# Another order of the blocks on every engine in both stacks of a two-stack attention kernel

**Trace summary.** How to read it: one execution, slowest core, us unless ns; L and a number is a source line. 1 busy time by engine, 2 the same in 40 slices (tenths; PEclk the granted TensorE clock), 3 DMA queues, 4 the chain that set the end, 5 groups by cost and what they waited for, 6 DMA issues and landing times. The chain is left out here.

```text
span 869.8 us, 37010 instructions; the slowest of 8 cores (861.9 to 869.8 us)
## 1 busy us (share of the span) xinstructions
PE 781.2 (90%) x14890; PEld 552.1 (63%) x14890; DVE 682.4 (78%) x1249; ACT 638.5 (73%) x1331; POOL 667.5 (77%) x1031
## 2 busy tenths in 40 slices
PE   5799999999899999999889977989989999999987
PEld 2367677677677776767664234667666676666764
DVE  5689899899799999989745056868878888888863
ACT  4588888888788888788745725766778867887664
POOL 4899899899799999998512038878888888888860
PEclk9999999999999999999999998999999999999999
DMA  8744444535525435322107002223524335242220
GB/s 242 222 141 119 111 132 123 142 89 154 153 52 160 143 94 161 91 78 58 51 2 226 19 1 50 73 75 96 155 75 126 91 99 156 76 125 75 72 54 11
DMA packets 56059, 90.72 MB, mean 104 GB/s; under 512 B 10064, under 2 KB 17232, under 8 KB 55888
## 3 DMA queue, kind: packets, MB, share of 16 engines
q1 hardware_dynamic: 55888, 88.34, 36.3%
HBM read 34.63 MB, written 9.63 MB: 51 GB/s over the span
## 5 line engine op out<-in xcount | busy, mean ns | idle before, releaser
L1304 POOL TENSOR_TENSOR rot<-t 128x512 f32<-128x512 f32 x168 | 213.2, 1274 | 27.8 <-DVE t L1106 24.1
L1343 POOL TENSOR_TENSOR qkn<-rot,rn 128x512 f32<-128x512 f32 x168 | 173.7, 1044 | 2.4 <-POOL rn L1325 0.2
L1105 DVE TENSOR_TENSOR t<-duo,table 128x512 f32<-128x512 f32 x168 | 115.4, 687 | 30.4 <-ACT sq L883 16.1
L883 ACT ACTIVATE sq<-duo 128x512 f32<-128x512 f32 x168 | 100.7, 600 | 45.7 <-PE duo L569 45.6
L1106 DVE TENSOR_TENSOR t<-duo,table 128x512 f32<-128x512 f32 x168 | 114.3, 680 | 0.0
L567 PE MATMUL duo<-w_pair,in_hi 128*128 128x512 f16 x252 | 99.9, 396 | 14.4 <-DVE t L1106 10.0
L601 PE MATMUL duo<-ident,qkn 128*128 128x128 f32 x672 | 106.5, 282 | 3.7 <-POOL qkn L1343 2.5
L1350 POOL TENSOR_TENSOR prob<-prob,smax 128x512 f32<-128x512 f32 x84 | 86.6, 1043 | 24.3 <-DVE smax L1125 24.0
L1112 DVE TENSOR_REDUCE n<-sq 128x16 f32<-128x1024 f32 x84 | 101.8, 1212 | 0.7
L568 PE MATMUL duo<-w_pair,in_hi 128*128 128x512 f16 x252 | 99.5, 395 | 0.0
L569 PE MATMUL duo<-w_pair,in_lo 128*128 128x512 f16 x252 | 99.3, 394 | 0.0
(11 more groups left out here) (162 smaller groups left out, 1638.9 us busy)
## 6 DMA issues: line engine op xcount, KB each, us to landing
arena<-arena SPq DMA_DIRECT2D x252, 128.0 KB
arena<-arena SPq DMA_DIRECT2D x168, 64.0 KB
w_stage<-in_wqkv SPq DMA_DIRECT2D x36, 256.0 KB, 5.1
w_split<-w_pair SPq DMA_DIRECT2D x36, 256.0 KB, 3.7
w_pair<-w_split SPq DMA_DIRECT2D x36, 256.0 KB, 3.8
lw<-in_layer_w SPq DMA_DIRECT2D x24, 256.0 KB, 3.5
lw<-in_layer_w SPq DMA_DIRECT2D x24, 170.5 KB, 3.4
lw<-in_layer_w SPq DMA_DIRECT2D x12, 192.0 KB, 4.5
```

Source lines behind the costliest of these rows:

```text
L883: act.activation(sq[:, c, :], proj[c % 2][:, :], ACT.Square).then_inc(act_sq, 1)
L1105: dve.tensor_tensor(t1[:, b, :].rearrange("p (h d) -> p h d", d=DH), src, cos, ALU.mult)
L1304: pool.tensor_tensor(rot[:, c, :], t1[:, c % 2, :], t2[:, c % 2, :], ALU.add).then_inc(pool_add, 1)
L1343: pool.tensor_tensor(qkn[:, c, :].rearrange("p (h d) -> p h d", d=DH), rot[:, c, :].rearrange("p (h d) -> p h d", d=DH), rn[:, c, :].unsqu ...
```

**Old kernel.**

| what | value |
|---|---|
| time, median of 3 runs | 873.37 us (870.98 to 890.79) |
| profiled execution, its own time | 871.6 us |
| span of its slowest core | 869.8 us |
| PE busy | 781.2 us (90%) |
| DVE busy | 682.4 us (78%) |
| ACT busy | 638.5 us (73%) |
| POOL busy | 667.5 us (77%) |

**Task.**

```python
x = x + 0.5 * ffn_ref(layernorm(x), ...)        # stack of DEPTH = 6 layers
x = x + attn_ref(layernorm(x), Wq, Wk, Wv, Wo)  # sigmoid attention, whole sequence
x = x + 0.5 * ffn_ref(layernorm(x), ...)        # the same stack again

for i in range(DEPTH):                          # one stack
    x = attn_layer(shift_tokens(x), Wqkv[i], q_scale[i], k_scale[i], Wo[i]) + x
    x = ffn_layer(shift_tokens(x), ln_g[i], ln_b[i], W1[i], b1[i], W2[i], b2[i]) + x
# attn_layer: project, l2norm, rotary, softmax in windows of 32 tokens that also see
#             the window before, 16 heads of 64, output product
# ffn_layer:  layernorm, a * gelu(gate), output product
```

**Change tried.** The four loop bodies of both stacks are written in another order, with other offsets of t. No operation, wait or product is added or removed. Each call stands under `if in_stack(...)` with its own tile-layer; these guard lines and the indentation are cut from the diff here. Offsets of one engine count from its own loop variable: `t` of TensorE and `t` of ScalarE need not mean the same moment.

```diff
--- before.py
+++ after.py
@@ -760,121 +760,114 @@
 head_pe(pe, k)
 for t in STEPS:
 if n == TILES[0]:
-z_centre(t - 6)
-z_replicate(t - 7)
-turn_weights(t - 2)
+turn_prob(t - 2, 0)
+project(t, 2)
+f_centre(t - 3)
+outputs(t - 2, 0, 0)
+turn_prob(t - 2, 1)
+f_var(t - 3)
+outputs(t - 2, 0, 1)
+turn_qk(t - 1, 0)
+project(t, 3)
+f_rep(t - 3)
+turn_qk(t - 1, 1)
+outputs(t - 2, 1, 0)
+outputs(t - 2, 1, 1)
+turn_qk(t - 1, 2)
+turn_qk(t - 1, 3)
+f_hidden(t - 3)
+turn_out(t - 2, 0)
+z_variance(t - 5)
+turn_out(t - 2, 1)
+scores(t - 1, 0)
+scores(t - 1, 1)
+f_w2(t - 3)
+values(t, 0)
-out_product(t - 4)
+z_centre(t - 4)
-project(t - 1, 1)
-turn_prob(t - 3, 0)
-project(t - 1, 2)
-f_centre(t - 4)
-turn_prob(t - 3, 1)
-outputs(t - 3, 0, 0)
+scores(t - 1, 2)
+scores(t - 1, 3)
+values(t, 1)
+project(t + 1, 0)
+turn_weights(t)
-turn_qk(t - 2, 0)
-f_var(t - 4)
-outputs(t - 3, 0, 1)
-turn_qk(t - 2, 1)
-outputs(t - 3, 1, 0)
-turn_qk(t - 2, 2)
-f_rep(t - 4)
-outputs(t - 3, 1, 1)
-project(t - 1, 3)
-turn_qk(t - 2, 3)
-f_hidden(t - 4)
-turn_out(t - 3, 0)
-turn_out(t - 3, 1)
-z_variance(t - 6)
-scores(t - 2, 0)
-f_w2(t - 4)
-scores(t - 2, 1)
-values(t - 1, 0)
-scores(t - 2, 2)
-scores(t - 2, 3)
+out_product(t - 2)
+project(t + 1, 1)
+z_replicate(t - 5)
+else:
 values(t - 1, 1)
+outputs(t - 2, 0, 1)
+outputs(t - 2, 1, 0)
+outputs(t - 2, 1, 1)
+turn_qk(t - 1, 1)
 project(t, 0)
-else:
-turn_qk(t, 2)
+project(t, 1)
+turn_qk(t - 1, 2)
+turn_qk(t - 1, 3)
+turn_out(t - 2, 0)
+turn_out(t - 2, 1)
+scores(t - 1, 0)
+scores(t - 1, 1)
+scores(t - 1, 2)
+scores(t - 1, 3)
+out_product(t - 2)
+project(t, 2)
+f_centre(t - 2)
+project(t, 3)
+f_var(t - 2)
 o_turn(t - 3)
-project(t + 1, 1)
-turn_qk(t, 3)
-turn_out(t - 1, 0)
-scores(t, 0)
+turn_prob(t - 1, 0)
+f_rep(t - 2)
-turn_out(t - 1, 1)
-scores(t, 1)
-scores(t, 2)
-scores(t, 3)
-out_product(t - 1)
-project(t + 1, 2)
-f_centre(t - 1)
-project(t + 1, 3)
-f_var(t - 1)
-turn_prob(t, 0)
-f_rep(t - 1)
-turn_prob(t, 1)
-outputs(t, 0, 0)
-f_hidden(t - 1)
-values(t + 1, 0)
-outputs(t, 0, 1)
-f_w2(t - 1)
-values(t + 1, 1)
-turn_qk(t + 1, 0)
-outputs(t, 1, 0)
-outputs(t, 1, 1)
-turn_qk(t + 1, 1)
-project(t + 2, 0)
+turn_prob(t - 1, 1)
+outputs(t - 1, 0, 0)
+f_hidden(t - 2)
+values(t, 0)
+turn_qk(t, 0)
+f_w2(t - 2)
 def act_program(act):
 def squares(T, c):
@@ -992,56 +985,68 @@
 head_act(act, k, high_in)
 for t in STEPS:
 if n == TILES[0]:
+next_high(t - 1)
+store_weights(t + 1)
-squares(t + 2, 0)
-exps(t, 0)
-exps(t, 1)
-store_prob(t, 0)
-f_square(t - 1)
+store_v(t + 2, 0)
+split_next(t + 2)
+store_v(t + 2, 1)
+squares(t + 3, 0)
+exps(t + 1, 0)
-squares(t + 2, 1)
-store_prob(t, 1)
+log_norm(t + 2, 1)
+squares(t + 3, 1)
+store_prob(t + 1, 0)
+exps(t + 1, 1)
+f_square(t)
+squares(t + 3, 2)
+store_prob(t + 1, 1)
+z_square(t - 2)
-squares(t + 2, 2)
-store_qk(t + 1, 0)
-store_qk(t + 1, 1)
+store_qk(t + 2, 0)
+squares(t + 3, 3)
+store_qk(t + 2, 1)
+f_affine(t)
 act.preload_act_table_set(TABLE_GELU)
-f_affine(t - 1)
-z_square(t - 3)
-store_qk(t + 1, 2)
+store_qk(t + 2, 2)
+store_qk(t + 2, 3)
+f_gelu(t)
+act.preload_act_table_set(TABLE_EXP)
+log_norm(t + 3, 0)
+store_out(t + 1, 0)
+store_out(t + 1, 1)
+else:
+f_square(t)
+exps(t + 1, 0)
 squares(t + 2, 3)
-store_qk(t + 1, 3)
-f_gelu(t - 1)
-act.preload_act_table_set(TABLE_EXP)
-split_next(t + 2)
-log_norm(t + 2, 0)
-next_high(t - 1)
-store_v(t + 2, 0)
-store_out(t, 0)
-store_out(t, 1)
-log_norm(t + 2, 1)
-store_weights(t + 1)
-store_v(t + 2, 1)
-else:
+exps(t + 1, 1)
+store_prob(t + 1, 0)
+f_affine(t)
+act.preload_act_table_set(TABLE_GELU)
 f_gelu(t)
@@ -1058,13 +1063,13 @@
 store_v(t + 2, 1)
 store_qk(t + 2, 0)
 store_qk(t + 2, 1)
+o_copy(t - 2)
 squares(t + 3, 0)
+squares(t + 3, 1)
 store_qk(t + 2, 2)
-squares(t + 3, 1)
 store_qk(t + 2, 3)
 store_out(t + 1, 0)
@@ -1072,21 +1077,6 @@
 log_norm(t + 3, 0)
 squares(t + 3, 2)
-f_square(t + 1)
-exps(t + 2, 0)
-squares(t + 3, 3)
-exps(t + 2, 1)
-store_prob(t + 2, 0)
-f_affine(t + 1)
-act.preload_act_table_set(TABLE_GELU)
-o_copy(t - 3)
 def dve_program(dve):
 def rotary(T, c):
@@ -1221,81 +1211,81 @@
 head_dve(dve, k)
 for t in STEPS:
 if n == TILES[0]:
-row_max(t + 1, 1)
-z_add(t - 1)
+scale_weights(t - 3)
 rotary(t + 3, 0)
 resid1(t)
-z_scale(t - 3)
-split_next(t + 2)
-sums(t + 1)
-f_veps(t)
 rotary(t + 3, 1)
 norm2(t + 3, 0)
+z_scale(t - 3)
+f_veps(t)
+sums(t + 1)
 f_scale(t)
+rotary(t + 3, 2)
+z_add(t - 1)
 scale_out(t + 1, 0)
 scale_out(t + 1, 1)
-rotary(t + 3, 2)
+rotary(t + 3, 3)
 f_gated(t)
 z_epsilon(t - 2)
-rotary(t + 3, 3)
+norm2(t + 3, 1)
+split_next(t + 2)
 resid2(t)
-norm2(t + 3, 1)
 add_mask(t + 2, 0)
 row_max(t + 2, 0)
 add_mask(t + 2, 1)
-scale_weights(t + 1)
+row_max(t + 2, 1)
 else:
-resid2(t - 2)
-scale_out(t - 1, 0)
-scale_out(t - 1, 1)
-rotary(t + 1, 0)
-rotary(t + 1, 1)
-norm2(t + 1, 0)
-o_add(t - 2)
-add_mask(t, 0)
-add_mask(t, 1)
-row_max(t, 0)
-resid1(t - 1)
-row_max(t, 1)
-f_veps(t - 1)
-rotary(t + 1, 2)
-f_scale(t - 1)
-rotary(t + 1, 3)
-norm2(t + 1, 1)
-f_gated(t - 1)
-sums(t)
+sums(t + 1)
+resid2(t)
+scale_out(t + 1, 0)
+scale_out(t + 1, 1)
+rotary(t + 3, 0)
+o_add(t)
+norm2(t + 3, 0)
+rotary(t + 3, 1)
+add_mask(t + 2, 0)
+add_mask(t + 2, 1)
+row_max(t + 2, 0)
+resid1(t + 1)
+row_max(t + 2, 1)
+f_veps(t + 1)
+rotary(t + 3, 2)
+f_scale(t + 1)
+rotary(t + 3, 3)
+norm2(t + 3, 1)
+f_gated(t + 1)
 def pool_program(pool):
 def add(T, c):
@@ -1380,62 +1370,63 @@
 for t in STEPS:
 if n == TILES[0]:
-add(t - 3, 3)
-next_low(t - 6)
+f_rstd(t - 3)
+normalise(t - 1, 2)
+normalise(t - 1, 3)
+add(t, 1)
-inv_norm(t - 3, 0)
-half_norm(t - 3, 1)
-normalise(t - 3, 0)
-subtract(t - 4, 0)
-subtract(t - 4, 1)
+next_table(t - 3)
+half_norm(t, 0)
+add(t, 2)
+add(t, 3)
+inv_norm(t, 0)
+half_norm(t, 1)
-inv_norm(t - 3, 1)
-normalise(t - 3, 1)
-normalise(t - 3, 2)
+next_low(t - 3)
+normalise(t, 0)
+carry(t)
+subtract(t - 1, 0)
+subtract(t - 1, 1)
-f_rstd(t - 5)
-normalise(t - 3, 3)
-add(t - 2, 0)
-z_power(t - 7)
-next_table(t - 5)
-half_norm(t - 2, 0)
-add(t - 2, 1)
-carry(t - 2)
-add(t - 2, 2)
+z_power(t - 5)
+normalise(t, 1)
+inv_norm(t, 1)
+add(t + 1, 0)
 else:
-normalise(t + 2, 2)
-normalise(t + 2, 3)
-carry(t + 2)
-add(t + 3, 0)
-add(t + 3, 1)
-half_norm(t + 3, 0)
-next_table(t + 1)
-inv_norm(t + 3, 0)
-subtract(t + 2, 0)
-subtract(t + 2, 1)
-f_rstd(t + 1)
-normalise(t + 3, 0)
-add(t + 3, 2)
-normalise(t + 3, 1)
-half_norm(t + 3, 1)
-add(t + 3, 3)
-inv_norm(t + 3, 1)
-next_low(t + 1)
+carry(t)
+add(t + 1, 0)
+half_norm(t + 1, 0)
+next_table(t)
+inv_norm(t + 1, 0)
+add(t + 1, 1)
+subtract(t, 0)
+subtract(t, 1)
+f_rstd(t - 1)
+normalise(t + 1, 0)
+add(t + 1, 2)
+normalise(t + 1, 1)
+half_norm(t + 1, 1)
+add(t + 1, 3)
+inv_norm(t + 1, 1)
+next_low(t - 1)
+normalise(t + 1, 2)
+normalise(t + 1, 3)
 with nc.Block() as block:
 block.sync(dma_program)
```

More of the change, by code:

```diff
@@ L762, in pe_program @@
                     if n == TILES[0]:
-                        if in_stack(t - 6):
-                            z_centre(t - 6)
-                        if in_stack(t - 7):
-                            z_replicate(t - 7)
                         if in_stack(t - 2):
-                            turn_weights(t - 2)
+                            turn_prob(t - 2, 0)
+                        if in_stack(t):
+                            project(t, 2)
+                        if in_stack(t - 3):
+                            f_centre(t - 3)
@@ new lines, in pe_program @@
+                        if in_stack(t - 2):
+                            outputs(t - 2, 0, 0)
+                            turn_prob(t - 2, 1)
+                        if in_stack(t - 3):
+                            f_var(t - 3)
+                        if in_stack(t - 2):
+                            outputs(t - 2, 0, 1)
+                        if in_stack(t - 1):
+                            turn_qk(t - 1, 0)
+                        if in_stack(t):
+                            project(t, 3)
@@ new lines, in pe_program @@
+                        if in_stack(t - 2):
+                            turn_out(t - 2, 0)
+                        if in_stack(t - 5):
+                            z_variance(t - 5)
+                        if in_stack(t - 2):
+                            turn_out(t - 2, 1)
+                        if in_stack(t - 1):
+                            scores(t - 1, 0)
+                            scores(t - 1, 1)
+                        if in_stack(t - 3):
+                            f_w2(t - 3)
@@ L813, in pe_program @@
-                        if in_stack(t - 2):
-                            scores(t - 2, 1)
-                        if in_stack(t - 1):
-                            values(t - 1, 0)
-                        if in_stack(t - 2):
-                            scores(t - 2, 2)
-                            scores(t - 2, 3)
+                            scores(t - 1, 2)
+                            scores(t - 1, 3)
+                        if in_stack(t):
+                            values(t, 1)
+                        if in_stack(t + 1):
```

(42 more changed lines are left out.)

77 lines of the change are left out of this document (6 added, 71 removed).

**Estimate beforehand.** TensorE was taken to bound both stacks. From 873.4 us, 2 to 7 in the first stack and 0 to 4 in the second, together 2 to 11, gave 862 to 871; it took 867, 8 times in 10 between 850 and 884.

**Outcome.** New time over old: 0.9962, so close to no change.

Over 22 runs of each the kernel took 871.3 us against 874.11 us before; the ratio is 0.9962, with a 95% interval of 0.9947 to 0.9977. That is 3.3 us less, clear of the measurement but well inside 2%. (The medians count every run and the ratio only those in which no die ran at a lower clock, so the medians alone show 2.8 us.) The profiled execution took 867.51 us, with a span of 865.7 us.

What follows compares the result with a forecast made beforehand.

Steps and rivals of the forecast that it cites:

- TensorE bounds both stacks, and only its idle time can be taken: Both stacks: TensorE busy 96.28 and 93.29 of 100 us; no work removed, so at most 36 us of idle time.
- The wait moves from turn_prob to project and keeps its size: First stack, TensorE: the 0.65 us wait for the exponential ahead of turn_prob moves to project, about the same size.
- Its reason, that the later resid2 on VectorE delays low_in: First stack: split_next and norm2 go ahead of resid2, which feeds low_in; low_in ended only 0.45 us before project began.
- Earlier squares and log_norm give 2 to 7 us in the first stack: ScalarE, first stack: these come earlier and take back 0.1 to 0.3 us per tile-layer, times 24.
- The second stack gives 0 to 4 us: Second stack: outputs end before turn_qk, so scale_out may start about 0.2 us earlier; 0 to 0.2 us times 18.
- The way to the slower side: First stack: later resid2 makes project wait 0.8 us more than turn_prob saves, 24 tile-layers, 19 us, giving 892 us.

**Why the prediction was right in direction and its gain about twice too large.**

The prediction was 867 us, 6.4 us below the kernel before. The change brought 3.3 us (ratio 0.9962, 0.9947 to 0.9977), and 871.3 us lie inside the range of 850 to 884. The direction was right, but the cause of the gain was not in the prediction: that the number lands this near is in part luck.

**The main cause.** The gain comes from the first stack, and there from fewer pauses of TensorE in its own instruction stream. With the new order in the first stack alone the ratio was 0.9957, in the second alone 0.9998. In 19 steps of the first stack, from one tile-layer to the next, these idle times in the middle of a block of matmuls fell from 6.8 to 2.9 us (mean of 8 cores), and the length from 322.8 to 320.0 us. Without the pauses the new order is no shorter, 317.1 against 316.0 us. The pauses are waits for instructions. They stand at one place in every 256 rows of TensorE, and in the kernel before each ended 1.2 to 1.6 us after the end of a 16 KB packet of the instruction queue. Adding 8 unread one-column matmuls in the head (32 instructions) moved the pause inside scores by exactly 16 matmuls and their weight loads, and adding 4 of them by 8. The new order gets shorter pauses because it breaks up the long runs of small matmuls, with large products between the parts of scores and outputs. The old one ran through the 183 rows ahead of a boundary in under 2.3 us at 8.5 of 53 boundaries, and 4.5 of its 6.8 us of pauses lie there; the new one never does (2.42 us at the least). It holds with the stream shifted by 32 instructions as well: 7.9 us of pauses in the old order, 2.5 in the new.

**TensorE bounds both stacks, and only its idle time can be taken.** Nothing contradicts it: TensorE's busy time in the 19 steps was 307.0 us before and 307.2 after, and all that changed was idle time.

**The wait moves from turn_prob to project and keeps its size.** This held. Core 5 waited 10.3 us for the exponential before; after, 4.9 us for low_in and 3.5 for the split weights. On the mean of 8 cores the listed waits went from 8.8 to 8.3 us.

**Its reason, that the later resid2 on VectorE delays low_in, was wrong.** With resid2 put back ahead of split_next in the changed kernel the wait for low_in rose from 4.8 to 6.2 us and the kernel went from 0.9962 to 1.0024. low_in stands behind inv_norm and half_norm in GpSimd's own queue. In that run it began at 214.20 us, when the output of resid2 had been ready since 212.35; in the changed kernel it began 0.08 us behind half_norm. The other 3.5 us of the new wait are for the split weights, which the later split_next delivers later. The reading took two ends 0.45 us apart for cause and effect without looking at what GpSimd did just before.

**Earlier squares and log_norm give 2 to 7 us in the first stack.** This is the step that failed. The first stack gained 2.8 us, inside the 2 to 7 but under the 4.5 that the sum counted in the middle, and by another mechanism: without the pauses there was no gain. The waits of PE in the kernel before (core 0, 40 to 400 us) had already listed them as "issue", 4.6 us inside outputs, 3.2 inside out_product and 0.8 inside scores, and the prediction gave them no term. Their fall by 3.9 us covers the whole gain.

**The second stack gives 0 to 4 us.** This term was mis-sized too: the sum counted about 2 us for it, and it measured 0.4, and with the new order in the second stack alone the ratio was 0.9998. The wait of 0.38 us ahead of scores did vanish from the list. But from the third turn_qk to out_product TensorE needed 4.09 us before (core 0, 657.19 to 661.93, less 0.65 for the project between them) and 4.10 after (core 5, 593.11 to 597.21). turn_out now waits for the same store of ScalarE and the fourth turn_qk for GpSimd, in gaps of 0.03 to 0.11 us that are too short to be listed. The usual step fell from 17.87 to about 17.75 us, and the pauses inside blocks, at every fourth tile-layer, grew from 4.9 to 5.6 us in 15 steps (10.6 and 5.6 us of "issue", the first less 5.7 for the wait ahead of scores) and took back the rest.

**The way to the slower side** (project waits some 0.8 us more than turn_prob saves, 892 us) did not occur. How much one block out of step can cost was seen when project 3 was put back behind two quarters of outputs on TensorE alone: 915.2 us, with ScalarE waiting 2.16 us for the late block and the rest of the chain behind it.

**The blocks of instructions.** In this case the instruction queue moved 1.95 MB in 119 packets, 16.4 KB each, one for every 256 rows of TensorE; in the 19 steps TensorE passed 53 boundaries before, 43 of them without a pause, and 52 after, 44 without. Where it paused, it lost 0.70 us on average before and 0.37 after. The Trainium skill, "Runtime: NRT & Kernel Launch", section "Instruction fetch mechanics", says that an engine's instructions stream in through blocks of 16 KiB, 256 instructions each, and that crossing a block boundary is mostly hidden. The trace agrees with both.

**What to carry to other kernels.**

When an order of blocks is tuned on a kernel of thousands of small matmuls, run each candidate also with a few unread matmuls in its head: 32 instructions cost 15 us here, over four times what the new order brought, so one measurement of an order mixes its merit with its alignment. To tell such a pause from a wait, number TensorE's rows in the trace: here the pauses stood at one remainder of 256. What shortened them was large products among the runs of small matmuls, so that no 183 rows passed in under 2.4 us.

Move a block on one engine only together with its consumers' places in the other engines' orders: project 3 put back by about 1.7 us on TensorE alone cost 43 us.

**What the runs showed of the hardware that was not expected.**

The pauses recur at the same matmul of every fourth tile-layer of the second stack: a tile-layer has 704 of TensorE's rows, and four have 2816, which is 11 times 256. Their length differs from core to core and run to run, 0.26 to 2.24 us at 15 matmuls before the end of scores. Their position follows the count of instructions; how many there are and how long they last follows how fast TensorE ran through the rows ahead of them and when the packet came.

A long pause can cost twice. In the kernels before and after, 19 of the 32 pauses of 1.5 us or more were followed by a granted clock under 0.95 over the next 5 us. The stretches of core 5, kernel before, around the pause of 1.74 us that ended at 562.71:

```profile
560.00:563.00 3.00, 1.26 (x98) 1.01 (x97) 0.79 (x1) 1.03 (x3) 2.67 (x6) 1.00 0.46 117
563.00:568.00 5.00, 5.00 (x31) 3.81 (x25) 3.14 (x6) 1.04 (x4) 2.20 (x4) 0.66 0.38 131
```

The granted clock (third number from the end) was 1.00 up to the pause and 0.66 in the 5 us behind it, so TensorE ran for most of them at its lower level of 1.2 GHz, and a projection matmul took 0.63 us instead of 0.38. In the kernel after, the same place had a pause of 0.98 us and the clock stayed at 1.00. The Trainium skill, "TensorE: Matmul & The Clock Gate", Part 1, says that the throttled state is the default and activity releases it, which agrees with these rows.

Small operations of GpSimd were slower while VectorE ran split_next. With resid2 put ahead of split_next, yc took 0.70 us and rn 0.47 in its shadow, against 0.26 and 0.22 elsewhere; in the kernel before they took 0.58 and 0.48 there.
